# Projection of a hybrid block on one core: inverse norms by GpSimd pow, layer norm applied on ScalarE, batches unrolled

**Trace summary.** One profiled execution on the slowest core, in us unless ns is written; L12 is line 12 of the kernel. 1 busy time (PEld: TensorE's weight loads), 2 busy tenths in 40 slices (PEclk: granted clock), 3 DMA queues, 4 the chain that ended last, 5 costly groups with the idle time before them and its releaser, 6 DMA issues. The chain is left out here.

```text
span 741.0 us, 13041 instructions
## 1 busy us (share of the span) xinstructions
PE 566.8 (76%) x3476; PEld 327.1 (44%) x3477; DVE 426.3 (58%) x1257; ACT 279.0 (38%) x756; POOL 356.7 (48%) x563
## 2 busy tenths in 40 slices
PE   2666406999999889988859996368686877399990
PEld 2333102555555445445536664135453655156660
DVE  7888883667768668757523331466476544133332
ACT  1544512444445435343215553125344142044550
POOL 6355353666656766774525556012233237435551
PEclk9988756999999999999989999559988775799995
DMA  8999000000000000000122221300000001122216
GB/s 276 385 378 379 32 0 0 1 1 2 1 2 2 7 12 12 8 8 19 36 51 72 71 71 55 98 1 1 1 2 2 4 26 50 48 64 72 71 57 180
DMA packets 40356, 47.40 MB, mean 64 GB/s; under 512 B 4464, under 2 KB 27632, under 8 KB 40048
## 3 DMA queue, kind: packets, MB, share of 16 engines
q1 hardware_dynamic: 35696, 37.30, 15.7%
q0 software_dynamic: 4608, 9.48, 3.8%
HBM read 16.16 MB, written 30.60 MB: 63 GB/s over the span
## 5 line engine op out<-in xcount | busy, mean ns | idle before, releaser
L874 ACT ACTIVATE probs<-bank 128x512 f32<-128x512 f32 (+1 forms) x192 | 87.0, 528 | 134.8 <-PE bank L787 132.9
L1142 POOL DMA_INDIRECT results<-big,homes x80 | 76.7, 958 | 91.3 <-ACT big L1280 91.3
L798 PE MATMUL bank<-probs,big 128*64 128x256 f32 (+3 forms) x512 | 85.5, 456 | 12.5 <-POOL probs L906 12.5
L906 POOL TENSOR_SCALAR_AFFINE_SELECT probs<-probs 128x128 f32<-128x128 f32 (+1 forms) x192 | 61.0, 342 | 69.4 <-ACT probs L874 68.9
L1214 PE MATMUL bank<-wff,big 128*128 x160 | 92.0, 658 | 0.3
L1297 DVE COPY homes<-big 128x1 int32 (+1 forms) x80 | 12.3, 154 | 106.1 <-PE bank L1209 106.1
L911 POOL TENSOR_TENSOR first_two<-probs 128x384 f32<-128x384 f32 x64 | 64.3, 1005 | 18.0 <-issue 15.0
L1270 ACT ACTIVATE big<-bank 128x256 f32<-128x256 f32 x80 | 30.7, 384 | 96.0 <-PE bank L1214 96.0
L1492 POOL TENSOR_SCALAR_AFFINE_SELECT big<-big 128x512 f32<-128x512 f32 x32 | 20.1, 653 | 71.3 <-ACT big L1668 71.3
L488 PE MATMUL bank<-wv,xnT 128*128 128x512 f32 x64 | 36.8, 714 | 21.2 <-ACT big L562 21.2
L798 PEld LDWEIGHTS bank<-probs,big 128*64 128x64 f32 x512 | 31.7, 138 | 47.6 <-issue 25.2
(11 more groups left out here) (240 smaller groups left out, 1137.3 us busy)
## 6 DMA issues: line engine op xcount, KB each, us to landing
slot_rows<-blank SPq DMA_DIRECT2D x2, 9804.0 KB, 51.6
big<-slot_rows SPq DMA_DIRECT2D x80, 64.5 KB, 1.9
qks<-results SPq DMA_DIRECT2D x16, 256.0 KB, 4.9
wff<-in_ffn_in SPq DMA_DIRECT2D x1, 2304.0 KB, 12.1
results<-big,homes POOLq DMA_INDIRECT x80, 2.3
wfo<-in_ffn_out SPq DMA_DIRECT2D x1, 1152.0 KB, 12.0
x<-in_x_in SPq DMA_DIRECT2D x4, 256.0 KB, 3.7
out<-x SPq DMA_DIRECT2D x4, 256.0 KB, 2.8
```

Of the source, the lines that this page charges most:

```text
L798: te.matmul(OB[p][DV * i:DV * (i + 1), k * P:T], Vs[:, s, k, 2 * p + i, :], probs[:, 2 * p + i, BLK[k]:BLK[k] + T - k * P], start=(k == 0) ...
L874: se.activation(probs[:, g, 512 * c:512 * c + WIDTH[c]], SB[c][:, 0:WIDTH[c]], ACT.Exp).then_inc(S["expd"], 1)
L906: last = ge.affine_select(out=blk, in_=blk, compare_op=ALU.is_ge, fill=0.0, base=0, pattern=[[0, n], [1, P]] if n > 1 else [[1, P]], chann ...
L1142: nc.gpsimd.indirect_dma_start(yg[f][:, :], bass.IndirectOffsetOnAxis(homes[:, j:j + 1], 0), ys[:, j % NB, :], None).then_inc(stored_y[j % ...
```

**Old kernel.**

| what | value |
|---|---|
| median of three runs | 750.36 us |
| the profiled execution's own time | 742.78 us |
| its span in the profile | 741.0 us |
| busy in the span: TensorE 566.8, VectorE 426.3, GpSimd 356.7, ScalarE 279.0 | us |
| projection, from the start to the last placed maximum on VectorE | 0 to 114.9 us |
| VectorE busy in 20 to 80 us of the span | 51.87 of 60 us |
| TensorE busy in 20 to 80 us of the span | 36.49 of 60 us |
| first clearing of the key buffer on GpSimd | 0.76 to 7.68 us |
| first layer norm ready in `xn` (VectorE) | 13.72 us |
| first wait-free read of the squares (VectorE, L692) | 22.99 us |
| layer norm applied to a batch of four tiles on VectorE | 1.12 to 1.35 us |
| copy of the bonus out of PSUM ahead of the scan | 0.68 us |

**Task.**

```python
x = x + attn_a(layernorm(x))      # 16 heads; the "projection" is the part ahead of its scores
x = x + ffn(layernorm(x))         # router, top 2 of 8 experts, and a shared expert
x = x + attn_b(layernorm(x))      # retention with group norm
x = x + ffn(layernorm(x))

# attn_a, projection:
Q = normalize((x @ W_q.T).reshape(b, t, 16, 4));  K = normalize((x @ W_k.T).reshape(b, t, 16, 4))
V = (x @ W_v.T).reshape(b, t, 16, 64)
Qn = normalize(einsum('bthd,hde->bthe', Q, W_nudge))
s = sigmoid(3 * (K @ simple_roots.T))             # 4 values a head
k_bonus = <product table of s> @ chamber_bonus    # one number per key and head
scores = Qn @ K.T * 0.5 + k_bonus                 # then causal softmax, @ V, @ W_out.T
```

**Change tried.** VectorE's Newton iteration `rsqrt` goes. Where it was called, VectorE signals, GpSimd raises to the power -0.5, and VectorE waits for that: on 4 or 12 columns for layer norms, on 192 columns for each projected batch (`norms`). ScalarE applies the layer norm in the projection (`scale_x`), with a per-token shift that VectorE makes. The maximum is scanned straight out of PSUM. The batch loops of the projection are written out. GpSimd's start is in another order. In the feed-forward stages, each gated token tile is signalled by itself.

```diff
-        def rsqrt(v, y, t):
-            ... (shift, subtract, three Newton steps of three instructions)
         def layernorm_stats(tiles, nth):
...
-            rsqrt(nv[:, own], lninv[:, own], nt[:, own])
+            ve.tensor_scalar(nv[:, own], mv[:, own, 1], EPS, None, ALU.add).then_inc(S["ln_var"], 1)
+            ve.wait_ge(S["ln_dev"], nth + 1)
+
+        def power_pool(pool, tiles, nth):
+            own = slice(tiles[0], tiles[-1] + 1)
+            pool.wait_ge(S["ln_var"], nth + 1)
+            nc.gpsimd.tensor_tensor(lninv[:, own], nv[:, own], halves[:, own], ALU.pow).then_inc(S["ln_dev"], 1)
...
# route_rows_act: inside the loop over tiles now
-            if len(GROUPS[f][q]) * TT - 1 in tiles:
                 last.then_inc(S["rows_gated"], 1)
# scatter_pool
-                pool.wait_ge(S["rows_gated"], sum(len(GROUPS[e]) for e in range(f)) + q + 1)
...
+                if k == 0:
+                    pool.wait_ge(S["rows_gated"], f * NT + t + 1)
...
# proj_act
+            def scale_x(b):
+                act.wait_ge(S["xn_turned"], b + 1)
+                act.wait_ge(S["ln_ready"], min(b, 1) + 1)
+                for t in range(TT):
+                    j = b * TT + t
+                    last = se.activation(xn[:, t, :], x[:, j, :], ACT.Identity, bias=shift[:, j:j + 1],
+                                         scale=lninv[:, j:j + 1])
+                last.then_inc(S["xn_ready"], 1)
...
             act.wait_ge(S["k_cleared"], 1)
             def batch(b, final=False):
                 copies(b)
+                if not final:
+                    scale_x(b + 1)
                 values(b, 0)
...
+            scale_x(0)
             copy_x(0)
-            with act.Fori(0, B - 1) as b:
+            for b in range(B - 1):
                 batch(b)
...
# proj_pool
-            ge.memset(ks.rearrange("p s n -> p (s n)"), 0.0)
...
             ge.memset(halves[:, 0:1], -0.5)
+            pool.drain()
+            power_pool(pool, range(TT), 0)
+            ge.memset(ks.rearrange("p s n -> p (s n)"), 0.0)
+            pool.drain()
+            ge.memset(ks.rearrange("p s (q n) -> p (s q) n", n=SLOT)[:, :, 27:30], 1.0)
+            pool.drain().then_inc(S["k_cleared"], 1)
+            power_pool(pool, range(TT, NT), 1)
...
-            with pool.Fori(0, B) as b:
+            def norms(b):
+                pool.wait_ge(S["n2_ready"], b + 1)
+                ge.tensor_tensor(rqk, nv[:, :], halves[:, 0:1].to_broadcast([P, 3 * J]), ALU.pow)\
+                    .then_inc(S["n2_inv"], 1)
+            norms(0)
+            for b in range(B):
                 pool.wait_ge(S["tanh_ready"], b + 1)
...
                                bon.rearrange("p (g t r) -> p t g r", g=NG, t=TT)).then_inc(S["bonus_ready"], 1)
+                if b < B - 1:
+                    norms(b + 1)
                 split(ge, bon, bpart, bonres)
...
# proj_dve: main(b) is cut in two, with the wait between
-            def main(b, first=False):
+            def norms(b):
                 dve.wait_ge(S["qk_out"], b + 2)
...
-                rsqrt(nv[:, :], rqk, nt[:, :])
+                dve.drain().then_inc(S["n2_ready"], 1)
+            def main(b):
+                dve.wait_ge(S["n2_inv"], b + 1)
...
-                ve.tensor_copy(bT[0:H, :], bank[5][0:H, :])
-                ve.drain()
-                ve.tensor_tensor_scan(mT[0:H, :], bT[0:H, :], bT[0:H, :], LOW, ALU.max, ALU.max)\
+                ve.tensor_tensor_scan(mT[0:H, :], ones[0:H, 0:1].to_broadcast([H, T]), bank[5][0:H, :], LOW, ALU.mult, ALU.max)\
...
-            main(0, first=True)
-            scale(2)
-            main(1)
-            scan(0)
-            with dve.Fori(2, B - 1) as b:
-                scale(b + 1)
+            norms(0)
+            main(0)
+            for b in range(1, B):
+                norms(b)
+                if b > 1:
+                    place_max(b - 2)
                 main(b)
-                place_max(b - 2)
                 scan(b - 1)
...
# retain_pool
+            power_pool(pool, range(TT), 2)
             select(0, 0)
+            power_pool(pool, range(TT, NT), 3)
```

More of the change, by code:

```diff
@@ L113, in hybrid_block_kernel @@
         nv = sb("nv", [P, 3 * J])
-        ny = sb("ny", [P, 3 * J])
-        nt = sb("nt", [P, 3 * J])
+        ny = sb("ny", [P, TT + 1])
+        shift = sb("shift", [P, NT])
         xn = sb("xn", [P, TT, D])
@@ L149, in hybrid_block_kernel @@
         mneg = take(J)
-        bT = take(T)
         mT = take(T)
@@ L173, in hybrid_block_kernel @@
             x_loaded x_rest loads loads_v loads_late consts_ready zero_set finished stored phase seen
-            fold_ready proj_ready xn_ready xn_turned xnT_ready qk_done qk_out qk_used v_done v_out
+            fold_ready proj_ready ln_var ln_dev ln_ready n2_ready n2_inv xn_ready xn_turned xnT_ready qk_done qk_out qk_used v_done v_out
             dots_ready tanh_ready sig_used bonus_ready bonus_turned max_ready max_turned max_used
@@ L202, in hybrid_block_kernel, with layernorm_stats @@
         ve = nc.vector
-        def rsqrt(v, y, t):
-            ve.tensor_scalar(y.bitcast(I32), v.bitcast(I32), 1, None, ALU.logical_shift_right)
-            ve.drain()
[L208 to L218, removed]
+        def layernorm_stats(tiles, nth):
             tiles = list(tiles)
@@ L473, in project @@
                 pe.wait_ge(S["xn_ready"], b + 1)
-                pe.sem_inc(S["seen"], 1)
                 for t in range(TT):
@@ L483, in project @@
                 last.then_inc(S["qk_done"], 1)
-                if isinstance(b, int) and b == 0:
+                if b == 0:
                     pe.wait_ge(S["loads_v"], 2 * 16)
@@ L519, in proj_pe @@
             turn_bonus(0)
-            with pe.Fori(1, B - 1) as b:
+            for b in range(1, B - 1):
                 project(b + 1)
@@ L611, in proj_pool @@
             ge = nc.gpsimd
-            ge.memset(ks.rearrange("p s n -> p (s n)"), 0.0)
-            pool.drain()
-            ge.memset(ks.rearrange("p s (q n) -> p (s q) n", n=SLOT)[:, :, 27:30], 1.0)
-            pool.drain().then_inc(S["k_cleared"], 1)
             ge.memset(ones[:, :], 1.0)
-            ge.memset(blank[:, :, :].rearrange("p c w -> p (c w)"), 0.0)
-            ge.memset(counts[:, 0, :], 0.0)
             ge.memset(halves[:, :], -0.5)
@@ L624, in proj_pool @@
             ge.memset(halves[:, 0:1], -0.5)
+            pool.drain()
[5 more added lines that the diff above has]
+            power_pool(pool, range(TT, NT), 1)
+            ge.memset(blank[:, :, :].rearrange("p c w -> p (c w)"), 0.0)
+            ge.memset(counts[:, 0, :], 0.0)
             pool.wait_ge(S["x_loaded"], 2 * 16)
@@ L638, in proj_pool @@
             pool.drain()
-            with pool.Fori(0, B) as b:
+            def norms(b):
[4 more added lines that the diff above has]
+            for b in range(B):
                 pool.wait_ge(S["tanh_ready"], b + 1)
-                pool.sem_inc(S["seen"], 1)
                 ge.tensor_scalar(sig, sig, 0.5, 0.5, ALU.mult, ALU.add)
@@ L671, in proj_dve, with shifts @@
             ve.tensor_copy(identb[:, :], ident).then_inc(S["consts_ready"], 1)
-            layernorm_stats(range(TT))
+            def shifts(own, nth):
+                layernorm_stats(range(own.start, own.stop), nth)
+                ve.scalar_tensor_tensor(shift[:, own], mv[:, own, 0], -1.0, lninv[:, own], ALU.mult, ALU.mult)\
+                    .then_inc(S["ln_ready"], 1)
+            shifts(slice(0, TT), 0)
             dve.sem_inc(S["qk_used"], 1)
@@ L676, in proj_dve @@
             dve.sem_inc(S["bonus_turned"], 1)
[L678 to L681, removed]
             def wide(v):
@@ L696, in main @@
                 ve.tensor_scalar(nv[:, 2 * J:3 * J], n2[:, 2 * J:3 * J], TINY, None, ALU.max)
-                ve.drain()
-                rsqrt(nv[:, :], rqk, nt[:, :])
+                dve.drain().then_inc(S["n2_ready"], 1)
+            def main(b):
+                dve.wait_ge(S["n2_inv"], b + 1)
                 rq, rk, ru = (rqk[:, i * J:(i + 1) * J] for i in range(3))
-                if not first:
+                if b > 0:
                     dve.wait_ge(S["tanh_ready"], b)
@@ L711, in main @@
                 dve.wait_ge(S["k_placed"], b + 1)
-                dve.sem_inc(S["seen"], 1)
                 split(ve, kv, kpart, res)
@@ L741, in place_max @@
                 ve.drain()
-            scale(0)
             dve.wait_ge(S["x_rest"], (B - 1) * 16)
             ve.drain()
-            layernorm_stats(range(TT, NT))
-            scale(1)
+            shifts(slice(TT, NT), 1)
             ve.memset(qs.rearrange("p s (q n) -> p (s q) n", n=SLOT)[:, :, 24:27], 1.0)
             ve.drain()
-            main(0, first=True)
-            scale(2)
-            main(1)
-            scan(0)
-            with dve.Fori(2, B - 1) as b:
-                scale(b + 1)
+            norms(0)
[4 more added lines that the diff above has]
+                    place_max(b - 2)
                 main(b)
```

(10 more changed lines are left out.)

**After the run.** Change in run time: +11.9%.

The changed kernel takes 837.15 us (median of 4 runs, 836.54 to 840.14) against 748.24 us of the kernel before on the same occasion: a ratio of 1.119, 95% interval 1.114 to 1.125. The change costs 89 us.

The account below looks back on a forecast made before the run. VectorE was taken to pace the projection, with GpSimd's wide pow replacing its Newton iteration on the path: +44, about -10, +3, -4 and -2 us, net +31 on 750, lowered to +25. Predicted 775 us, range 735 to 800.

Parts of the forecast that it names:

- GpSimd's bonus chain: In the projection, GpSimd's bonus work of some 10 us was said to come ahead of each next pow.
- the estimate of 15.7 us for the pow: In the projection, VectorE waits for GpSimd's 192-column pow, put at 0.80 + 191 x 0.078 = 15.7 us.
- The sum: Whole kernel: four times 15.7 - 4.6 is +44 us; with the other terms, net +31 on 750.
- VectorE's other savings: In the projection, these and the placing of maxima inside the pow wait were to give back about 10 us.
- The strongest counter-case: Projection: a 192-column pow in 4 us, mostly hidden, gains about 5 us, whole 740 us; faster by over 1%: 0.30.
- The late start: At the start, ScalarE's cleared-key-buffer wait precedes the first layer norm and clearing follows the first pow: about +3 us.
- The scatters: In the second feed-forward stage, signalling gated rows by tile starts the scatters about 4 us earlier.
- The 2 us for the first feed-forward and the retention's first layer norm: In these two stages the change was to save about 2 us more.

**Why the prediction was right in kind and wrong in size.**

The main cause of the 89 us is the length of GpSimd's pow on 192 columns, 30.9 us for each of four batches where VectorE's Newton iteration had taken 4.6. With VectorE's Newton iteration put back and all the rest of the change kept, the kernel took 737.98 us, ratio 0.990 (0.986 to 0.994) to the kernel before; with the pow's place, width and semaphores kept but a subtraction in it, 734.57 us; with the wide pow as the only change, 853.73 us.

- That a wide pow on GpSimd would stand on the path and more than undo the VectorE work it saves was right, and so was the reason: keys can't be split before it, and the next eviction waits for the keys. In the trace after, VectorE idles 110.0 us for it, and a batch takes 45.1 us instead of 22.1. GpSimd's bonus chain does come between two pows, 9.7 us of it, but it runs beside the 14.2 us that VectorE needs there anyway.
- The step that failed is the estimate of 15.7 us for the pow. It took 0.80 us for one column and 1.03 us for four, found 0.078 us a column, and drew the line to 192. The price is 0.159 us a column, and the pow took 30.9 us: four times 15.2 us too little, 61 us, where the forecast of +25 us missed the measured +89 by 64. The trace before gave a warning: the one-column pow came at 578 ns as well as at 800, and (1.03 - 0.58) / 3 is 0.15. The prediction took the median; the 0.22 us between the two lengths is as large as the whole step on which the slope rested. Why the one-column pow has two lengths isn't shown, so before the runs neither slope was the safer one.
- The sum would have been nearly right with the right length. Four times 30.9 - 4.6 is 105. The other terms were -10 (VectorE's other savings, and the placing of maxima in the wait), +3 (a later start), -4 (earlier scatters) and -2 (the other stages). That comes to +92, against +94 between the two profiled spans and +89 between the medians. Part of this is luck: by the traces the -10 was nearer -12, the -2 was -0.6, and attention added 2.4 that no term had. The same from the other side: with the pow cut to 96 columns, 15.6 us long as the prediction had assumed, the kernel took 778.34 us in one run, 34.9 us over the kernel before, where the sum gave +31.
- The sum gave +31, and the forecast was lowered to +25 because a wide pow may cost less per column than a narrow one. That went the wrong way: from 12 to 96 and from 96 to 192 columns the price is the same 0.159 us. The strongest counter-case, a 192-column pow in 4 us, fell by the same number.
- The late start was right: in the trace after, the layer norm on ScalarE waits for the cleared key buffer, and the first squares are read at 26.28 us instead of 22.99, +3.3 where about +3 was said.
- The scatters were right: in the second feed-forward stage the stretch from the first to the last scatter shrank from 49.8 us (590.9 to 640.7) to 45.6 (688.9 to 734.5), 4.2 us where about 4 was said.
- The 2 us for the first feed-forward and the retention's first layer norm were too many. The scatters of the first feed-forward stage shrank by 0.3 us (130.2 to 129.9), and the stretch from the retention's first sum to the second stage's first scatter by 0.3 us (126.3 to 126.0).
- Attention became about 2.4 us longer from its first to its last copy of turned queries (199.4 to 201.8 us). The kernel with the Newton iteration back has no wide pow and shows 201.8 us too, so it doesn't hang on the pow. It goes with TensorE's granted clock: in the first 12 us of attention and the 12 us after them it was 0.62 and 1.00 before, and 0.50 and 0.78 after, and four matmuls of 32x512 took 0.90 us before and 1.24 after. With the Newton iteration back it was 0.50 and 0.78 too. A share of 0.50 is the lower of the clock's two levels, 1.2 of 2.4 GHz; in the 16 us ahead TensorE had been busy much the same, 3.1 us before (from 100 us) and 3.2 us after (from 197 us). Why the clock rose later stays open.

**What to carry to other kernels.**

Before work moves to another engine, price it at the width it will have there; where the trace has only narrow instances, work the slope out from the minimum and the maximum as well as from the median, because an error in the slope is multiplied by the whole width. Here the median gave 15.7 us and the minimum would have given 29; a spread as large as the step between two widths means that the slope isn't known yet. The balance changes with the width: four columns of pow took 1.03 us against 2.6 us of Newton iteration, 192 columns 30.9 us against 4.6. Whether the narrow exchange pays was not tested by itself, and VectorE's waits for the two narrow pows of the start (1.1 and 3.8 us) count against it. When a bundle loses, undo its most expensive part alone: here the remainder was worth 1%.

**What the runs showed of the hardware.**

On GpSimd a pow of two float32 operands took 1.02 us at 4 columns, 2.27 at 12, 15.62 at 96 and 30.93 at 192, by 128 partitions: close to a straight line, 0.156 us a column from 4 to 12 and 0.159 from there on. One column took 0.56 to 0.80 us. A subtraction of 192 columns took 0.505 us on the same engine, one sixtieth. The Trainium skill, in the page GPSIMD Engine Reference, section Performance versus the Vector engine, gives about 1 cycle per element for VectorE and 2.6 for GpSimd, measured on an addition of two tensors. It concludes that "use DVE for elementwise" stays the rule until GpSimd's software is better pipelined. The trace agrees with the rule; for this function the distance is far larger than the page's figures for an addition: VectorE's eleven instructions over the same 192 columns took 4.6 us, a seventh of the one pow.

The length of VectorE's own instructions went with what GpSimd did beside them. The subtraction of 256 columns in the splitting of keys took 1.45 us at 61.61 us of the span after, while GpSimd made the bonus with operations of 512 columns, and 0.42 us at 104.00, while GpSimd split 64 columns. The 64-column steps of the placing of maxima took 0.20 to 0.23 us in the middle of a 30.9 us pow, and 0.20 to 0.24 in the trace before: the pow is long, but these runs show no cost of it to the 64-column instructions beside it. No wider VectorE work lay beside a pow of 192 columns.
